# Where the high and low parts of the streamed weights are made: three engines before, ScalarE and VectorE after

### What is the reference?

```python
# x (2,256,512), ctx (2,512,512): 32 query heads, 8 key/value heads of 128
q = rmsnorm(layernorm(x) @ q_proj_w.T) ; k = rmsnorm(ctx @ k_proj_w.T) ; v = ctx @ v_proj_w.T
attn = softmax(q @ k.T / sqrt(128) + mask)          # 4 query heads share one k, v
x = x + (attn @ v) @ o_proj_w.T
y = layernorm(x)
hits = softmax(y @ centroids.T / 0.1) > 0.01
dense = y @ weight.T + bias
x = x + where(any(hits, 1)[:, None] & any(hits, 0)[assignments][None, :], dense, 0)
```

### Which lines change?

ScalarE no longer scales a piece in place and then casts it: one activation reads the raw piece with the scale and writes the f16 high part. The low part is one VectorE operation (raw piece times scale, minus the high part) in place of a GpSimd subtraction. The four low parts stand in the same steps as before, at the end of the step in VectorE's order instead of GpSimd's.

```diff
--- before.py
+++ after.py
@@ -72,12 +72,10 @@
     NK = T * HALVES
     LN_TILES = TT + 1
 
-    Q_SCALED = {(0, 0): (0, 1, 2), (0, 1): (3,)}
     Q_HIGH = {(0, 1): (0, 1), (0, 2): (2, 3)}
     Q_LOW = {(0, 1): (0,), (0, 2): (1, 2), (0, 3): (3,)}
     LAST_F_LOW = {(1, 2): (0,), (1, 3): (1,), (2, 2): (2,), (2, 3): (3,)}
     FIRST_Q_LOW = {(0, 1): (0,), (0, 2): (1,), (0, 3): (2, 3)}
-    O_SCALED = {(1, 0): (0, 1), (1, 1): (2, 3)}
     O_HIGH = {(1, 2): (0, 1), (1, 3): (2, 3)}
     O_LOW = {(1, 2): (0,), (1, 3): (1, 2), (2, 0): (3,)}
@@ -169,7 +167,6 @@
         wv_hi, wv_lo = [sem(f"wv_hi{h}") for h in range(HALVES)], [sem(f"wv_lo{h}") for h in range(HALVES)]
         wq_hi, wq_lo, wo_hi, wo_lo = sem("wq_hi"), sem("wq_lo"), sem("wo_hi"), sem("wo_lo")
         wf_hi, wf_lo, cen_hi, cen_lo = sem("wf_hi"), sem("wf_lo"), sem("cen_hi"), sem("cen_lo")
-        wq_scaled, wo_scaled, wf_scaled = sem("wq_scaled"), sem("wo_scaled"), sem("wf_scaled")
 
         ident_zeroed, ident_ready, consts_ready = sem("ident_zeroed"), sem("ident_ready"), sem("consts_ready")
         mask_ready, qk_w_step, qk_w_ready = sem("mask_ready"), sem("qk_w_step"), sem("qk_w_ready")
@@ -525,15 +522,9 @@
                                      V_BANK[half][:], ACT.Copy,
                                      scale=V_SCALE / (C_SCALE * W_SCALE)).then_inc(v_hi, 1)
 
-            def w_scale(src, k, scaled_sem):
-
-                at = stage[:, src, ds(k * N, N)]
-                nc.scalar.activation(at, at, ACT.Copy, scale=W_SCALE).then_inc(scaled_sem, 1)
-
-            def w_high(slot, src, k, hi_sem, scaled_sem, count):
-                act.wait_ge(scaled_sem, count)
-                nc.scalar.copy(w_parts[:, slot, HI, ds(k, 1)].rearrange("p o n -> p (o n)"),
-                               stage[:, src, ds(k * N, N)]).then_inc(hi_sem, 1)
+            def w_high(slot, src, k, hi_sem):
+                nc.scalar.activation(w_parts[:, slot, HI, ds(k, 1)].rearrange("p o n -> p (o n)"),
+                                     stage[:, src, ds(k * N, N)], ACT.Copy, scale=W_SCALE).then_inc(hi_sem, 1)
 
             act.wait_ge(ctx_loaded[0], 16)
             split_ctx(0, 0)
@@ -558,13 +549,12 @@
                 k_square(t, 0)
                 k_part(t - 1, 1)
                 v_part(t, 0)
-                w_scale(WQ_STAGE, t - 1, wq_scaled)
                 k_square(t, 1)
                 k_part(t, 0)
                 x_part(t - 1, QTB, xT_done, t)
                 act.wait_ge(ctx1_loaded, 16)
                 split_ctx(t + TB - 1, t - 1)
-                w_high(WQ, WQ_STAGE, t - 1, wq_hi, wq_scaled, t)
+                w_high(WQ, WQ_STAGE, t - 1, wq_hi)
                 v_part(t, 1)
             act.wait_ge(mask_loaded, 16)
             nc.scalar.activation(mask[:], mask[:], ACT.Copy, scale=-S_SCALE).then_inc(mask_ready, 1)
@@ -591,9 +581,6 @@
             k_square(T - 1, 0)
             k_part(T - 2, 1)
             first_q_square(2)
-            act.wait_ge(wq_loaded, 32)
-            for k in range(C):
-                w_scale(WQ_STAGE, k, wq_scaled)
             k_square(T - 1, 1)
             k_part(T - 1, 0)
             act.wait_ge(k_ss, NK)
@@ -668,30 +655,20 @@
                                 act.wait_ge(v_proj_done, NK)
                             elif not last_group:
                                 act.wait_ge(o_proj_done, TT * g)
-                        if (tt, h) == (0, 0) and not first_group:
+                        if (tt, h) == (0, 1):
                             act.wait_ge(*((wo_loaded, 16 * G) if last_group else (wq_loaded, 16 * g + 32)))
-                        for k in () if first_group else Q_SCALED.get((tt, h), ()):
-                            if last_group:
-                                w_scale(WO_STAGE, k, wo_scaled)
-                            else:
-                                w_scale(WQ_STAGE, k, wq_scaled)
                         for k in Q_HIGH.get((tt, h), ()):
                             if last_group:
-                                w_high(LAST_WO, WO_STAGE, k, wo_hi, wo_scaled, R * (G - 1) + k + 1)
+                                w_high(LAST_WO, WO_STAGE, k, wo_hi)
                             else:
-                                w_high(WQ, WQ_STAGE, k, wq_hi, wq_scaled, C * g + C + k + 1)
-                        if (tt, h) == (1, 0):
+                                w_high(WQ, WQ_STAGE, k, wq_hi)
+                        if (tt, h) == (1, 2):
                             act.wait_ge(*((wf_loaded, 16) if last_group else (wo_loaded, 16 * g + 16)))
-                        for k in O_SCALED.get((tt, h), ()):
-                            if last_group:
-                                w_scale(WF_STAGE, k, wf_scaled)
-                            else:
-                                w_scale(WO_STAGE, k, wo_scaled)
                         for k in O_HIGH.get((tt, h), ()):
                             if last_group:
-                                w_high(WF, WF_STAGE, k, wf_hi, wf_scaled, k + 1)
+                                w_high(WF, WF_STAGE, k, wf_hi)
                             else:
-                                w_high(WO, WO_STAGE, k, wo_hi, wo_scaled, R * g + k + 1)
+                                w_high(WO, WO_STAGE, k, wo_hi)
 
             group(0, first_group=True)
             with act.Fori(1, G - 1) as g:
@@ -765,6 +742,11 @@
                 at = lambda s: vals[:, s, ds(t, 1), half * GH:(half + 1) * GH].rearrange("p o g d -> p (o g d)")
                 low_part(at(LO), V_BANK[half][:], V_SCALE / (C_SCALE * W_SCALE), at(HI)).then_inc(v_lo, 1)
 
+
+            def staged_low(slot, src, k, hi_sem, count, lo_sem):
+                dve.wait_ge(hi_sem, count)
+                at = lambda s: w_parts[:, slot, s, ds(k, 1)].rearrange("p o n -> p (o n)")
+                low_part(at(LO), stage[:, src, ds(k * N, N)], W_SCALE, at(HI)).then_inc(lo_sem, 1)
 
             ctx_low(0, 0)
             for c in range(C):
@@ -818,6 +800,7 @@
                 k_norm(t, 1)
                 x_low(tt, QTB, t)
                 ctx_low(t + TB - 1, t - 1)
+                staged_low(WQ, WQ_STAGE, t - 1, wq_hi, t, wq_lo)
                 v_low(t, 1)
@@ -937,6 +920,17 @@
                             add_out(u - 2, (tt + 2) % TT)
                         if h == 3 and has_v:
                             q_low(v, (tt + 3) % TT, QTB)
+                        for k in (FIRST_Q_LOW if first_group else Q_LOW).get((tt, h), ()):
+                            if last_group:
+                                staged_low(LAST_WO, WO_STAGE, k, wo_hi, R * (G - 1) + k + 1, wo_lo)
+                            else:
+                                staged_low(WQ, WQ_STAGE, k, wq_hi, C * g + C + k + 1, wq_lo)
+                        for k in (LAST_F_LOW if last_group else O_LOW).get((tt, h), ()):
+                            if last_group:
+                                staged_low(WF, WF_STAGE, k, wf_hi, k + 1, wf_lo)
+                            else:
+                                staged_low(WO, WO_STAGE, k, wo_hi, R * g + k + 1, wo_lo)
+
                         if last_group:
                             if (tt, h) == (1, 1):
                                 ffn_constants()
@@ -1081,12 +1075,6 @@
                 nc.gpsimd.tensor_scalar(w_parts[:, slot, HI, k], block[:, k * N:(k + 1) * N], W_SCALE, 1.0,
                                         ALU.mult, ALU.mult).then_inc(hi_sem, 1)
 
-            def w_low(slot, src, k, hi_sem, count, lo_sem):
-
-                pool.wait_ge(hi_sem, count)
-                at = lambda s: w_parts[:, slot, s, ds(k, 1)].rearrange("p o n -> p (o n)")
-                nc.gpsimd.tensor_tensor(at(LO), stage[:, src, ds(k * N, N)], at(HI), ALU.subtract).then_inc(lo_sem, 1)
-
             def inv_rms(side, ss_sem, eps_sem, rms_sem, n):
 
                 summed = held(pool, n + 1)
@@ -1122,7 +1110,6 @@
                 nc.gpsimd.tensor_tensor(ln_rstd[:, 0:1], ln_var[:, 0:1], neg_half[:, 0:1],
                                         ALU.pow).then_inc(ln_rstd_ready, 1)
                 inv_rms(1, k_ss, k_eps, k_rms, HALVES * t + 1)
-                w_low(WQ, WQ_STAGE, t - 1, wq_hi, t, wq_lo)
             with pool.Fori(LN_TILES, T) as t:
                 inv_rms(0, k_ss, k_eps, k_rms, HALVES * t)
                 inv_rms(2, q_ss, q_eps, q_rms, t - LN_TILES)
@@ -1161,17 +1148,6 @@
                         if past(i, 1) and not (first_group and (tt, h) == (0, 1)):
                             normalise(i - 1, (h + 3) % R)
 
-                        for k in (FIRST_Q_LOW if first_group else Q_LOW).get((tt, h), ()):
-                            if last_group:
-                                w_low(LAST_WO, WO_STAGE, k, wo_hi, R * (G - 1) + k + 1, wo_lo)
-                            else:
-                                w_low(WQ, WQ_STAGE, k, wq_hi, C * g + C + k + 1, wq_lo)
-                        for k in (LAST_F_LOW if last_group else O_LOW).get((tt, h), ()):
-                            if last_group:
```

(4 more changed lines are left out.)

### Where does the old version spend its time?

One profiled execution on the slowest core, in us unless ns is written; L12 is line 12 of the kernel. 1 busy time (PEld: TensorE's weight loads), 2 busy tenths in 40 slices (PEclk: granted clock), 3 DMA queues, 4 the chain that ended last, 5 costly groups with the idle time before them and its releaser, 6 DMA issues.

```text
span 547.9 us, 9513 instructions
## 1 busy us (share of the span) xinstructions
PE 520.6 (95%) x2757; PEld 274.5 (50%) x2757; DVE 372.5 (68%) x842; ACT 328.3 (60%) x690; POOL 245.2 (45%) x326
## 2 busy tenths in 40 slices
PE   4899999989999999999999999999999999999995
PEld 1355544545555555455555554554555455555552
DVE  5966655576666776676667666767676667777877
ACT  1344443568567756765776587658755775677520
POOL 6633332275326633663356345526542662375300
PEclk9999999999999999999999999999999999999999
DMA  8680020000400030011003000300040002000002
GB/s 281 255 281 27 0 77 0 2 1 1 155 0 2 2 153 1 0 70 83 0 0 144 10 0 0 153 0 0 0 153 0 0 0 77 1 1 1 1 1 77
DMA packets 7379, 27.49 MB, mean 50 GB/s; under 512 B 1025, under 2 KB 1153, under 8 KB 5057
## 3 DMA queue, kind: packets, MB, share of 16 engines
q1 hardware_dynamic: 7360, 27.27, 13.5%
HBM read 26.22 MB, written 1.05 MB: 50 GB/s over the span
## 4 chain that ended last, share of the span: by engine, by line
PE 61%; issue 13%; POOL 12%; DVE 10%; POOLq 1%; ACT 1%; DMA 1%; DVEq 0%; SPq 0%
PE q_proj L255 15%; PE pv L374 11%; PE scores L351 9%; PE turn L261 9%; PE scores L255 6%; POOL ring L1139 5%; POOL w_parts L1088 4%; DVE ss L739 3%; PE o_proj L255 3%; PE pv L255 3%; PE q_turn L261 2%; DVE w_parts L723 2%; PE o_proj L390 2%; POOL rms L1103 2%; POOL ss_eps L1100 1%
## 5 line engine op out<-in xcount | busy, mean ns | idle before, releaser
L888 DVE CUSTOM_DVE_ANT_0 ring<-scores,mask 128x512 f32<-128x512 f32 x128 | 88.4, 691 | 75.8 <-PE scores L351 71.4
L622 ACT CAST ctx_mem<-turn 128x512 f16<-128x512 f32 x128 | 74.8, 584 | 102.4 <-PE turn L261 102.2
L1139 POOL TENSOR_SCALAR ring<-ring,inv_total 128x512 f32<-128x512 f32 x128 | 88.6, 692 | 84.7 <-DVE inv_total L879 78.3
L894 DVE TENSOR_TENSOR ctx_mem<-turn,ctx_mem 128x512 f16<-128x512 f32 x128 | 87.9, 686 | 25.6 <-ACT ctx_mem L622 25.6
L351 PE MATMUL scores<-kT,qT 128*128 (+1 forms) x384 | 103.8, 379 | 0.0
L615 ACT ACTIVATE ring<-ring,neg_max 128x512 f32<-128x512 f32 x128 | 92.8, 725 | 3.1 <-DVE neg_max L888 2.9
L374 PE MATMUL pv<-ctx_mem,vals 128*128 128x512 f16 x384 | 93.2, 379 | 0.0
L255 PE MATMUL q_proj<-w_parts,xT 128*128 128x512 f16 x384 | 88.2, 379 | 4.8 <-POOL w_parts L1088 4.8
L390 PE MATMUL o_proj<-w_parts,attnT 128*128 128x512 f16 x384 | 88.1, 379 | 0.0
L1088 POOL TENSOR_TENSOR w_parts<-stage,w_parts 128x512 f16<-128x512 f32 (+1 forms) x68 | 78.2, 1159 | 17.8 <-ACT w_parts L535 14.0
L261 PE MATMUL turn<-ident,ring 128*128 128x128 f32 x512 | 79.0, 277 | 5.3 <-POOL ring L1139 2.0
(11 more groups left out here) (96 smaller groups left out, 517.8 us busy)
## 6 DMA issues: line engine op xcount, KB each, us to landing
stage<-in_wq SPq DMA_DIRECT2D x8, 1024.0 KB, 6.4
stage<-in_wo SPq DMA_DIRECT2D x8, 1024.0 KB, 4.8
stage<-in_wk SPq DMA_DIRECT2D x8, 256.0 KB, 5.6
stage<-in_wv SPq DMA_DIRECT2D x4, 256.0 KB, 6.0
ring<-in_wv SPq DMA_DIRECT2D x4, 256.0 KB, 7.2
acc<-in_x SPq DMA_DIRECT2D x1, 1024.0 KB, 10.4
stage<-in_ctx SPq DMA_DIRECT2D x1, 1024.0 KB, 5.0
stage<-in_wf SPq DMA_DIRECT2D x1, 1024.0 KB, 11.0
```

The costliest lines, as they stand in the source:

```text
L622: nc.scalar.copy(pT[:, tt % 2, HI, :, h * P:(h + 1) * P], TR[h % 2][:].rearrange("p (k q) -> p k q", k=TB)).then_inc(pT_hi, 1)
L888: nc.vector.tensor_tensor_reduce(ring[:, h], S[h % 2][:], mask[:, tt % QB], 1.0 / S_SCALE, BIG, ALU.add, ALU.min, neg_max[:, h:h + 1]).the ...
L894: nc.vector.tensor_tensor(at(LO), TR[h % 2][:].rearrange("p (k q) -> p k q", k=TB), at(HI), ALU.subtract).then_inc(pT_lo, 1)
L1139: nc.gpsimd.tensor_scalar(ring[:, h], ring[:, h], inv_total[:, h:h + 1], P_SCALE, ALU.mult, ALU.mult).then_inc(probs_ready, 1)
```

### What were the times without the change?

| | before |
|---|---|
| median of 3 runs | 551.25 us (550.29 to 551.75) |
| profiled execution, span | 547.9 us |
| TensorE busy | 520.6 us, 95% |
| VectorE busy | 372.5 us, 68% |
| ScalarE busy | 328.3 us, 60% |
| GpSimd busy | 245.2 us, 45% |
| granted TensorE clock | 1.00 in nearly all of the span |
| scaling in place, ScalarE line 531 | 38.7 us, 68 times, 617 ns each |
| high parts, ScalarE line 535 | 38.5 us, 68 times, 612 ns each |
| low parts, GpSimd line 1088 | 78.2 us, 68 times, 1159 ns each |

### Faster or slower?

Slower: a run takes 0.66% more time than it did.

The changed kernel takes 553.91 us (median of 5, 553.30 to 555.45) beside 551.09 us before: a ratio of 1.0066, 95% interval 1.0046 to 1.0086. The profiled execution of after is the longest of its five, and what is lost in it, 5.6 us of span (553.5 against 547.9), is more than the medians show: executions of one kernel differ with the mean granted clock, from 553.3 us at 0.995 to 555.5 us at 0.991 for the change, whose longest is the one profiled, and from 549.4 us at 0.999 to 552.6 us at 0.996 for the kernel before, profiled at 0.999.

What follows compares the result with a forecast made beforehand. TensorE was taken to bound the groups. To 551.25 us it added 12: 1.7 us in each of six groups, 10 us, plus 2 for the first and last, about 563 us; it predicted 562 us, range 554 to 570.

Steps and rivals of the forecast that it cites:

- TensorE bounds the groups: TensorE stands still almost only when unit 1's first projection waits for GpSimd's last wq low part: 4.8 us over seven groups.
- ScalarE's saved pass of 38.7 us: ScalarE's saved pass over 68 pieces ends no wait that TensorE has, so it is worth nothing by itself.
- the fourth low part ends 0.9 us later: Steady group, wq: VectorE ends at 279.7 us, GpSimd at 278.76; TensorE's projection starts about 0.9 us later.
- The output projection waits 0.8 us: Before the output projection, four wo low parts add 2.8 us against VectorE's idle time; wait about 0.8 us.
- The first and the last group may add 2 us: First group, where VectorE has more to do, and last, with shorter units: may add 2 us together.
- a term that the sum had only as a remark: The addition for the first and last groups: 2 us.
- the term that carried the sum: Later wq projection and output projection wait, together 1.7 us in each of six groups: 10 us.
- The strongest way to the other side: VectorE fits the low parts into its idle time and all the projection's waits vanish: about 546 us; faster 0.08.

### Why the prediction had the direction and not the size

The main cause of the measured 2.8 us is one wait in the first of eight groups. The last two low parts of its query weights stand behind three other operations in VectorE's order, of which the first waits 1.58 us for ScalarE; TensorE stands still for 3.81 us instead of 1.69, and in the profile of the change its granted clock falls from 1.00 to 0.50 in that time, so that the next 12 matmuls take 5.30 us instead of 2.76. With only these two low parts moved ahead in VectorE's order the kernel took 549.57 us, 0.25% (0.09 to 0.41%) less than before, and 0.6 us less by the medians; with only these two of 68 moved to VectorE it took 553.69 us, 0.56% (0.39 to 0.74%) more.

Point by point:

- *TensorE bounds the groups, and the wait for the low parts is what a change there can touch.* Right as to the wait, which came to 7.0 us over seven groups instead of 4.8; but nearly all that was added lies in one group, and the fall of the clock behind it, up to 2.5 us on the 12 matmuls, was not in the step.
- *ScalarE's saved pass of 38.7 us is worth nothing.* Right: with the pass kept and the low parts moved, the kernel took 554.75 us, 0.74% (0.52 to 0.97%) more than before, against 0.66% (0.46 to 0.86%) for the change; a gain below some 0.3% would not show.
- *In each steady group the fourth low part ends 0.9 us later on VectorE than on GpSimd.* Wrong, and this is the step that failed. The sum took 8 operations of the order and 4 new ones at the length of their rows, 7.4 us. With 0.16 us of waiting in it, it measured 6.45 us, because the rows of operations that follow one another overlap by about 0.08 us: a low part with a row of 0.68 us costs 0.60. The kernel before could have told it: there an operation of 0.69 us starts at 276.53 and the next at 277.14.

```profile
276.53 0.69 DVE L894 TENSOR_TENSOR ctx_mem<-turn,ctx_mem 128x512 f16<-128x512 f32 x1 [0.21 <-ACT ctx_mem L622]
277.14 0.74 DVE L723 SCALAR_TENSOR_TENSOR qT<-q_turn,qk_w,qT 128x512 f16<-128x512 f32 x1
```

From the norm's end in the kernel before, at 272.28 us, 6.45 us lead to 278.73 us, and GpSimd's last low part ended at 278.76: a tie, and the wait is 0.53 us where it was 0.51. Twelve errors of about 0.08 us, all of one sign, made 0.9 us for each group, over 5 us in six, out of nothing.
- *The output projection waits 0.8 us in each group as well.* Wrong, in part by the same lengths: the four low parts take 2.4 us of VectorE's time, 0.60 each, where the sum had 2.8; the idle time of VectorE ahead of that projection, which it took as 1.7 us, was 1.54 before the change. The last low part of those weights ends at 300.14 us, and the projection's first weights are loaded at 300.25, with no wait. How the rest of the 0.8 us was absorbed no run separates.
- *The first and the last group may add 2 us.* Far too small, and not worked out: the profiled execution has 5.1 us in the first and 0.76 in the last. The order in the first group was there to read. Three operations of VectorE stand ahead of the two low parts, and the first of them had waited 1.49 us for ScalarE before the change as well. What the prediction left out is the clock. With TensorE kept busy by 16 more matmuls, of no use otherwise, during the same wait, the clock stayed at 1.00, the 12 matmuls took 2.76 us, and the kernel took 552.77 us; that is 0.43% (0.26 to 0.60%) more than before, the price of the change where the clock does not fall.
- *Slower, with a chance of 0.87.* The direction came out, but by a term that the sum had only as a remark; the term that carried the sum was zero. So the direction is luck in part, and so is a time that ends only just below the range. With the two low parts in another place the same moved work took 0.25% less than before. The strongest way to the other side, that VectorE fits the work into its idle time, was nearly what happened in all groups but the first and the last, though the waits there did not vanish, as it had them, but stayed at 0.53 us.

The last group's 0.76 us come with the low parts that VectorE makes there: with only the two low parts of the first group moved, the last group lost 0.02 us, and with all moved it lost 0.74 us where ScalarE still scaled in place, and 0.77 where the two of the first group stood ahead in VectorE's order. In the last group VectorE has more to do in units that are shorter, and one wait of a turn for GpSimd's normalised row is 1.00 us where it was 0.32, the first line before, the second after:

```profile
508.95 0.66 PE L261 MATMUL turn<-ident,ring 128*128 128x128 f32 x4 [0.32 <-POOL ring L1139]
...
514.57 0.66 PE L258 MATMUL turn<-ident,ring 128*128 128x128 f32 x4 [1.00 <-POOL ring L1126]
```

That GpSimd starts later there because VectorE's inverses stand behind the low parts is read from the order, not shown by a run of its own.

### What carries over to other kernels?

Add up an engine's queue by the distance from start to start of neighbours that did not wait, not by the lengths of rows. When work moves to an engine with a fixed order, look at what stands ahead of it in that order and what those instructions wait for, in the first and last pass as well as the steady one: here the place of two instructions decided between 0.66% more and 0.25% less than before. And a wait that lets the main engine go idle can cost more than its length, since the clock may fall in it.

### What did the runs show of the hardware?

A single idle time of 3.8 us of TensorE halved its granted clock, for about 7 us in the profile of the change (123.2 to 130 us, worked out from the granted clock of 0.81, 0.50 and 0.99 in stretches of 2 us); with 16 matmuls in the same wait the clock stayed at 1.00, and in the one profile of the kernel before, with 1.7 us at the same place, it did too. Twelve matmuls behind the wait took 5.30 us in the profile of the change and in that of the kernel with only two low parts moved (wait 3.39 us), and 4.45 us in that of the kernel with the scaling pass kept (wait 3.81 us), where the clock fell only at about 124.6 us, after TensorE had started again. So the cost varies: the mean granted clock of the five runs of the change is 0.990, 0.991, 0.995, 0.995 and 0.996. It is 0.993 to 0.996 in 11 of 28 runs of the kernel before as well; where the clock fell in those no trace shows.

The Trainium skill, "TensorE: Matmul & The Clock Gate", section "What's actually happening", says that the slow clock is the array's default state and that activity releases it. By that rule, the traces agree: 0.50 behind the idle wait, 1.00 with matmuls in it. The Trainium skill says in the same section, of a kernel's start, that the count of slow matmuls differs between runs of one kernel; behind a wait in the middle of this one, the five mean clocks of the change differ as well.

Operations of VectorE with rows of 0.68 to 0.69 us (128x512, f32 inputs) started 0.60 to 0.61 us apart where they followed one another without a wait.
